# A gated cross-attention and FFN kernel: the order of the work of its last slot and its closing part

## The edit

The change touches the last slot and what follows it. On TensorE, the out projection of tile 30 moves behind an up piece and a quarter of a down; the values of tile 31 are computed ahead of the last quarter of tile 27's down; the first quarter of tile 29's down is placed ahead of the out projection of tile 31 and the second quarter behind it. Tile 29's down goes to the bank `mix_ps` instead of `tr_a`, tile 30's to `tr_a` instead of `mix_ps`, and tile 31's to `k_ps` (first 256 columns) and `score_ps[1]` (last 256 columns), one half of the columns after the other. The last output is formed and stored in two column halves. A down of tile 29 or 31 now also waits for the low parts of the hidden values by its own blocks. The lists of ScalarE, VectorE and GpSimd are put in another order; on VectorE the out projection's sum and the row statistics of tile 30 come ahead of the low parts of three of tile 31's four probability blocks. The removed `closing_slot` lists are those printed above and are left out of the diff here.

```diff
--- before
+++ after
@@ -362,6 +362,11 @@
             def store(t, i):
                 sp.wait_ge(out_ready, t + 1)
                 sp.dma_start(out[bass.ds(t, 1), :, :], out_sb[i % 2][:, :]).then_inc(out_free[i % 2], 16)
+
+            def store_half(i):
+                cols = slice(i * (D // 2), (i + 1) * (D // 2))
+                sp.wait_ge(out_ready, NT + i)
+                sp.dma_start(out[NT - 1, :, cols], out_sb[1][:, cols]).then_inc(out_free[1], 16)
 
             def last_transposes():
 
@@ -494,10 +499,12 @@
             for t in range(6, NT - 1):
                 slot(t)
             last_transposes()
-            for i in range(LAG):
+            for i in range(LAG - 1):
                 store(NT - LAG + i, i)
             for i in range(2):
-                sp.wait_ge(out_free[i], 16 * (NT // 2 + 1))
+                store_half(i)
+            for i in range(2):
+                sp.wait_ge(out_free[i], 16 * (NT // 2 + 1 + i))
 
 
         @block.tensor
@@ -564,21 +571,25 @@
                         last = nc.tensor.matmul(dst[:, half], w, ft[i][:, C + c, :], start=False, stop=(c == C - 1))
                 last.then_inc(up_done, 1)
 
-            def ffn_down(t, blocks, dst):
+            def ffn_down(t, blocks, dst, cols=slice(0, 512)):
 
                 i = t // 2 % 2
                 if 0 in blocks and dst is mix_ps:
                     pe.wait_ge(attn_ready, min(2 * NT, 2 * (t + LAG) + 2))
                 for m in blocks:
-                    if t % 2 == 0 and m % 2 == 0:
+                    if (t % 2 == 0 or t > NT - LAG) and m % 2 == 0:
                         pe.wait_ge(hlo_ready, UP * (t - t % 2) + m // 2 + 1)
                     if t == 0:
                         pe.wait_ge(tern_ready, (NU + m) // 2 + 1)
                     row = slice(m * R + t % 2 * P, m * R + t % 2 * P + P)
-                    nc.tensor.matmul(dst[:, :], ht_hi[i][:, row], w2[:, m, :], start=(m == 0), stop=False)
-                    last = nc.tensor.matmul(dst[:, :], ht_lo[i][:, row], w2[:, m, :], start=False, stop=(m == M - 1))
+                    nc.tensor.matmul(dst[:, cols], ht_hi[i][:, row], w2[:, m, cols], start=(m == 0), stop=False)
+                    last = nc.tensor.matmul(dst[:, cols], ht_lo[i][:, row], w2[:, m, cols], start=False, stop=(m == M - 1))
                     if m == M - 1:
                         last.then_inc(down_done, 1)
+
+            def down_after(ready, n, t, blocks, dst, cols=slice(0, 512)):
+                pe.wait_ge(ready, n)
+                ffn_down(t, blocks, dst, cols)
 
             def square_sums(t):
 
...
@@ -916,24 +901,52 @@
             ffn_down(1, range(0, 4), mix_ps)
             for t in range(6, NT - 1):
                 slot(t)
-            closing_slot()
-
+            t, s, g = NT - 1, NT - 2, NG - 1
+            scores(t)
+            ffn_down(s - LAG, range(4, 12), mix_ps)
+            ffn_up(g, 2, 0, up_b)
+            ffn_down(s - LAG, range(12, 15), mix_ps)
+            ffn_down(s - LAG, range(15, 16), mix_ps)
+            square_sums(s - LAG)
+            project_out(s)
+            ffn_up(g, 2, 1, up_ps)
+            down_after(plo_ready, 4 * t + 1, t - LAG, range(0, 4), k_ps)
+            ffn_down(t - LAG, range(4, 8), k_ps)
+            ffn_down(t - LAG, range(8, 12), k_ps)
+            ffn_up(g, 2, 2, up_b)
+            values(t)
+            ffn_down(t - LAG, range(12, 16), k_ps)
+            ffn_up(g, 2, 3, up_ps)
+            ffn_up(g, 3, 0, up_b)
+            ffn_up(g, 3, 1, up_ps)
+            ffn_down(NT - 3, range(0, 4), mix_ps)
+            project_out(t)
+            ffn_down(NT - 3, range(4, 8), mix_ps)
+            down_after(out_ready, NT - LAG, NT - LAG, range(0, 4), k_ps)
+            ffn_up(g, 3, 2, up_b)
+            ffn_up(g, 3, 3, up_ps)
+
+            ffn_down(NT - LAG, range(4, 8), k_ps)
             last_piece(0)
+            last_piece(1)
+            last_piece(2)
             ffn_down(NT - LAG, range(8, 12), k_ps)
-            last_piece(1)
+            last_piece(3)
+            square_sums(NT - LAG)
+            ffn_down(NT - 3, range(8, 12), mix_ps)
+            last_piece(4)
+            last_piece(5)
+            last_piece(6)
+            down_after(x1_ready, NT, NT - 2, range(0, 4), tr_a)
             ffn_down(NT - LAG, range(12, 16), k_ps)
-            square_sums(NT - LAG)
-            pe.wait_ge(x1_ready, NT)
-            for n in range(2, 6):
-                last_piece(n)
-                ffn_down(NT - 3, range(4 * n - 8, 4 * n - 4), tr_a)
-            last_piece(6)
+            ffn_down(NT - 3, range(12, 16), mix_ps)
             last_piece(7)
-            pe.wait_ge(out_ready, NT - LAG)
-            ffn_down(NT - 2, range(0, 16), mix_ps)
+            ffn_down(NT - 2, range(4, 8), tr_a)
+            ffn_down(NT - 2, range(8, 12), tr_a)
+            ffn_down(NT - 2, range(12, 16), tr_a)
+            down_after(out_ready, NT - LAG + 1, NT - 1, range(0, 16), k_ps, slice(0, D // 2))
             square_sums(NT - 2)
-            pe.wait_ge(out_ready, NT - 2)
-            ffn_down(NT - 1, range(0, 16), tr_a)
+            down_after(relu_ready, UP * NT - 1, NT - 1, range(0, 16), score_ps[1], slice(D // 2, D))
 
 
         @block.scalar
...
@@ -1390,12 +1362,68 @@
             squares(1, 0, 2)
             for t in range(6, NT - 1):
                 slot(t)
-            closing_slot()
-            for j in range(2):
-                for f in range(UP):
-                    relu(NG, j, f, score_ps[1 + (UP * j + f) % 3])
-                    halves(NG, j, f)
-                    squares(NG, j, f)
+            t, s, g = NT - 1, NT - 2, NG - 1
+            halves(g, 1, 3)
+            exps(t, 0)
+            probs_hi(t, 0)
+            squares(g, 1, 3)
+            exps(t, 1)
+            probs_hi(t, 1)
+            exps(t, 2)
+            probs_hi(t, 2)
+            exps(t, 3)
+            relu(g, 2, 0, up_b)
+            halves(g, 2, 0)
+            normed_hi(s)
+            probs_hi(t, 3)
+            relu(g, 2, 1, up_ps)
+            relu(g, 2, 2, up_b)
+            halves(g, 2, 1)
+            squares(g, 2, 0)
+            attention_hi(t)
+            halves(g, 2, 2)
+            relu(g, 2, 3, up_ps)
+            squares(g, 2, 1)
+            relu(g, 3, 0, up_b)
+            squares(g, 2, 2)
+            halves(g, 2, 3)
+            squares(g, 2, 3)
+            halves(g, 3, 0)
+            relu(g, 3, 1, up_ps)
+            halves(g, 3, 1)
+            normed_hi(t)
+            squares(g, 3, 0)
+            relu(g, 3, 2, up_b)
+            relu(g, 3, 3, up_ps)
+            halves(g, 3, 2)
+            squares(g, 3, 1)
+            squares(g, 3, 2)
+            halves(g, 3, 3)
+            squares(g, 3, 3)
+            relu(NG, 0, 0, score_ps[1])
+            halves(NG, 0, 0)
+            relu(NG, 0, 1, score_ps[2])
+            relu(NG, 0, 2, score_ps[3])
+            halves(NG, 0, 1)
+            halves(NG, 0, 2)
+            squares(NG, 0, 0)
+            squares(NG, 0, 1)
+            squares(NG, 0, 2)
+            relu(NG, 0, 3, score_ps[1])
+            halves(NG, 0, 3)
+            relu(NG, 1, 0, score_ps[2])
+            halves(NG, 1, 0)
+            squares(NG, 0, 3)
+            relu(NG, 1, 1, score_ps[3])
+            squares(NG, 1, 0)
+            halves(NG, 1, 1)
+            squares(NG, 1, 1)
+            relu(NG, 1, 2, score_ps[1])
+            halves(NG, 1, 2)
+            relu(NG, 1, 3, score_ps[2])
+            halves(NG, 1, 3)
+            squares(NG, 1, 2)
+            squares(NG, 1, 3)
 
 
         @block.vector
@@ -1515,6 +1543,15 @@
                 dve.wait_ge(out_free[j % 2], 16 * (2 * g - 1 + j // 2))
                 nc.vector.scalar_tensor_tensor(out=out_sb[j % 2][:, :], in0=src[:, :], scalar=h_gain[:, j % 2:j % 2 + 1],
                                                in1=x1[j][:, :], op0=ALU.mult, op1=ALU.add).then_inc(out_ready, 1)
+
+            def last_out(i):
+
+                cols = slice(i * (D // 2), (i + 1) * (D // 2))
+                dve.wait_ge(down_done, NT + i)
+                dve.wait_ge(hgain_ready, NT // 2)
+                dve.wait_ge(out_free[1], 16 * (NT // 2))
+                nc.vector.scalar_tensor_tensor(out=out_sb[1][:, cols], in0=score_ps[i][:, cols], scalar=h_gain[:, 1:2],
+                                               in1=x1[3][:, cols], op0=ALU.mult, op1=ALU.add).then_inc(out_ready, 1)
 
             def hidden_mean_square(g, j):
                 n = pairs_before(g, j)
...
@@ -2069,13 +2085,31 @@
             x_lo(7)
             for t in range(6, NT - 1):
                 slot(t)
-            closing_slot()
+            t, s, g = NT - 1, NT - 2, NG - 1
+            score_tops(t)
+            probs_lo(t, 0)
+            hidden_mean_square(g, 2)
+            ffn_out(g, 2, mix_ps)
+            x1_out(s, 2)
+            x1_stats(s, 2)
+            probs_lo(t, 1)
+            probs_lo(t, 2)
+            normed_lo(s)
+            probs_lo(t, 3)
+            attention(t, 0)
```

(64 more changed lines are left out.)

## What the kernel has to compute

```python
x = x + tanh(g_xattn) * attention(layernorm(x), ctx)      # q, k with rms_norm; out projection
h = square(relu(einsum('bsd,hd->bsh', layernorm(x), w1))) # w1, w2: ternary weights
hn = h * rsqrt(mean(h * h, axis=-1) + eps)
x = x + tanh(g_ffn) * einsum('bsh,dh->bsd', hn, w2)
```

## The kernel as it stood

| what | before |
|---|---|
| time, median of 3 runs | 927.48 us (927.08 to 929.34) |
| the profiled execution's own time | 927.75 us |
| its span in the profile | 926.0 us |
| TensorE (PE) busy | 881.6 us (95%) |
| ScalarE (ACT) busy | 800.3 us (86%) |
| VectorE (DVE) busy | 711.8 us (77%) |
| GpSimd (POOL) busy | 561.8 us (61%) |
| granted TensorE clock, mean | 0.989 of full speed |

### One profiled run, no edit

One profiled execution on the slowest core, in us unless ns is written; L12 is line 12 of the kernel. 1 busy time (PEld: TensorE's weight loads), 2 busy tenths in 40 slices (PEclk: granted clock), 3 DMA queues, 4 the chain that ended last, 5 costly groups with the idle time before them and its releaser, 6 DMA issues.

```text
span 926.0 us, 22335 instructions
## 1 busy us (share of the span) xinstructions
PE 881.6 (95%) x7557; PEld 523.8 (57%) x7557; DVE 711.8 (77%) x1545; ACT 800.3 (86%) x1608; POOL 561.8 (61%) x616
## 2 busy tenths in 40 slices
PE   4787799999999999999999999999999999999998
PEld 2343365555656666555656666565566665556664
DVE  5999999988788787878788787878788787866301
ACT  4998999898998888899898888989988888989673
POOL 2421256577667666667677666667677666656674
PEclk9998899999999999999999999999999999999999
DMA  7786957567666766666677665676667555765210
GB/s 290 221 198 137 180 132 120 103 128 134 123 121 126 131 116 103 120 126 128 123 128 127 124 113 110 123 127 122 120 131 131 115 120 108 122 109 89 62 24 34
DMA packets 319745, 115.76 MB, mean 125 GB/s; under 512 B 305168, under 2 KB 305168, under 8 KB 318096
## 3 DMA queue, kind: packets, MB, share of 16 engines
q1 hardware_dynamic: 319632, 114.34, 62.7%
HBM read 30.67 MB, written 8.39 MB: 42 GB/s over the span
## 4 chain that ended last, share of the span: by engine, by line
PE 84%; ACT 4%; DVE 4%; DMA 4%; issue 3%; SPq 0%; POOL 0%; DVEq 0%; ACTq 0%; POOLq 0%
PE mix_pair L578 11%; PE mix_pair L579 11%; PE up_pair L563 11%; PE up_pair L564 11%; PE score_pair L516 5%; PE score_pair L517 5%; PE score_pair L518 5%; PE mix_pair L516 3%; PE mix_pair L517 3%; PE mix_pair L518 3%; PE score_ps L516 3%; PE score_ps L517 3%; PE score_ps L518 3%; PE score_pair L643 2%; DMA pt<-p_rows 2%
## 5 line engine op out<-in xcount | busy, mean ns | idle before, releaser
L563 PE MATMUL up_pair<-ft,w 128*128 128x256 f16 x960 | 214.5, 272 | 3.1 <-DMA ft<-x_rows 2.4
L564 PE MATMUL up_pair<-ft,w 128*128 128x256 f16 x960 | 214.6, 273 | 0.0
L2136 POOL TENSOR_TENSOR big<-h_sb,big 128x512 f16<-128x512 f32 x128 | 154.4, 1206 | 51.4 <-ACT h_sb L1005 32.6
L578 PE MATMUL mix_pair<-w,big 128*128 128x512 bf16 x480 | 182.2, 380 | 0.0
L579 PE MATMUL mix_pair<-w,big 128*128 128x512 bf16 x480 | 181.9, 379 | 0.0
L2146 POOL TENSOR_TENSOR hh_sum<-hh_sum,hh_sb 128x512 f32<-128x512 f32 x112 | 142.7, 1274 | 31.0 <-ACT hh_sb L1023 30.6
L2091 POOL TENSOR_TENSOR ln_rstd<-ln_in,minus_half 128x1 f32<-128x1 f32 x64 | 46.5, 726 | 127.8 <-issue 104.4
L563 PEld LDWEIGHTS up_pair<-ft,w 128*128 128x128 bf16 x960 | 93.7, 98 | 20.0 <-DMA ft<-x_rows 3.4
L564 PEld LDWEIGHTS up_pair<-ft,w 128*128 128x128 bf16 x960 | 93.8, 98 | 15.8
L1065 ACT ACTIVATE score_pair<-score_pair,exp_bias,exp_scale 128x128 f32<-128x128 f32 x256 | 93.6, 429 | 1.8 <-DVE exp_bias L1592 1.7
L1065 ACT ACTIVATE score_ps<-score_ps,exp_bias,exp_scale 128x128 f32<-128x128 f32 x256 | 94.3, 440 | 0.0
(11 more groups left out here) (229 smaller groups left out, 2282.9 us busy)
## 6 DMA issues: line engine op xcount, KB each, us to landing
x_sb<-in_x SPq DMA_DIRECT2D x32, 256.0 KB, 3.4
ctx_sb<-in_ctx_t SPq DMA_DIRECT2D x32, 256.0 KB, 3.4
out<-out_sb SPq DMA_DIRECT2D x32, 256.0 KB, 3.4
big<-in_w_fc_t SPq DMA_DIRECT2D x4, 1024.0 KB, 5.3
big<-in_w_proj_t SPq DMA_DIRECT2D x4, 1024.0 KB, 5.3
pt<-p_rows SPq DMA_TRANSPOSE x128, 3.2
big<-in_wq_t SPq DMA_DIRECT2D x1, 1024.0 KB, 7.7
big<-in_wk_t SPq DMA_DIRECT2D x1, 1024.0 KB, 9.9
```

The lines of the kernel that those rows point to most:

```text
L563: nc.tensor.matmul(dst[:, half], w, ft[i][:, c, :], start=(c == 0), stop=False)
L564: last = nc.tensor.matmul(dst[:, half], w, ft[i][:, C + c, :], start=False, stop=(c == C - 1))
L578: nc.tensor.matmul(dst[:, :], ht_hi[i][:, row], w2[:, m, :], start=(m == 0), stop=False)
L2136: nc.gpsimd.tensor_tensor(ht_lo[i][:, rows], h_sb[k % 3][:, :], ht_hi[i][:, rows], ALU.subtract).then_inc(hlo_ready, 1)
```

## On the chip

Run time stayed within half a per cent, down by 0.32%.

After the change the kernel took 924.67 us (median of 11 runs, 922.54 to 927.93), and 927.58 us before it (11 runs, 925.99 to 929.34). The ratio is 0.9968, with a 95% interval of 0.9954 to 0.9982: about 3.0 us less, between 1.7 and 4.3 us. The forecast was 924.3 us.

The account below looks back on a forecast made before the run. TensorE was taken to bound the closing part: 2.8 us of idle time, about 0.35 us of VectorE's last pass and 0.1 us of store, less 0.2 us, summed to 3.1 us. Predicted: 924.3 us, 8 in 10 between 922.9 and 926.8.

Parts of the forecast that it names:

- The idle times vanish: Closing part, TensorE: work fills the waits of 1.05 and 1.96 us, all but 0.1 to 0.3 us; 2.8 us gained.
- The first wait, for the transposed attention: Ahead of tile 31's out projection: 8.8 us of work against a 6.9 us chain, so the 1.05 us vanish.
- The second wait, for the transposed normed rows: Behind tile 31's out projection: 8.8 us of work against an 8.9 us chain; of 1.96 us, 0.1 to 0.3 stay.
- Work placed where TensorE waits removes the idle time: Closing part: quarter downs of 1.75 us each fill TensorE's waits without adding columns; 2.8 us of idle time goes.
- The tail gives 0.45 us: Kernel's end, last output in column halves: VectorE's last pass about 0.35 us shorter, the last store about 0.1 us.
- the store's term: Last store at the kernel's end: of its 2.5 us from issue to end, about 0.1 us goes.
- The late transpose of the probability blocks costs 0.2 us: Tile 31's attention: blocks transposed some 3 us later, about as its values reach TensorE; 0.2 us charged against the gain.
- The way to the slower side, ScalarE and GpSimd behind in the last pieces: Last eight pieces: with the late transpose, TensorE held 4 us or more, time 929 us; any slower result got 0.07.

## Afterwards

### Why the prediction was right, and what it left out

The main cause of the measured 3.0 us (0.32%): TensorE lost 1.05 us and 1.96 us of idle time ahead of two matmul groups of the last tile, because quarters of downs (8 matmuls, 1.7 us each) now stand where it waited and ScalarE's and GpSimd's lists were reordered to keep up. It got 0.19 us of new idle time, and the tail behind its last matmul became 0.69 us shorter. From the last score matmul to the end the profiled executions show 82.16 us before and 78.58 us after.

1. *The idle times vanish: about 2.8 us.* Right in the sum, 2.82 us. The first wait, for the transposed attention, needed less than forecast. The forecast put three up pieces and two quarter downs against it, 8.8 us of work for a chain of 6.9 us. With the first quarter of tile 29 taken out again there was still no wait: the quarter of tile 27 with the three up pieces, 7.0 us of matmuls, was enough. The second wait, for the transposed normed rows, was forecast to keep 0.1 to 0.3 us, from a chain of 8.9 us and 8.8 us of work behind the read of the projection. TensorE had none, but with nothing to spare: the work was 885.90 - 877.42 = 8.5 us, and the rows' transposing DMA, issued at 882.76 us, took 3.1 us to land. The DMA issues, before and then after:

```profile
880.24 1.79 SPq L346 DMA_TRANSPOSE ft<-x_rows  x1
```

```profile
882.76 1.33 SPq L346 DMA_TRANSPOSE ft<-x_rows  x1
```

   So the chain took 8.4 us. ScalarE took the rows up at once (before, 0.4 us late), the DMA took 3.1 us and not 3.3 us, and VectorE's pass for the low part took 0.90 us and not 0.69 us. Both terms of the forecast were too long, and that they cancelled is luck: with a chain of 8.9 us and this work 0.4 us of wait would have stayed, more than the range that the forecast gave. With the two quarters of tile 29 put back behind the square sums, 1.57 us of this wait came back and the closing stretch was 1.42 us longer, so it is the quarters that fill it.

2. *Work placed where TensorE waits removes the idle time.* This step was missing a condition, and it is the weak one. The forecast counted what TensorE has to do while it waits, and took the new order of the other engines' lists only as a risk. With TensorE's new order and the halved tail, but the old lists of ScalarE, VectorE and GpSimd, the closing stretch took 81.55 us: of the 3.58 us only 0.61 us were left, the worth of the tail. Two places carry this:
   - With two quarter downs ahead of it, an up piece's relu comes later than the normed rows of tile 31. In the old list ScalarE does that relu first. With this one line moved, the rows waited from 883.25 to 885.39 us, TensorE idled 2.18 us, and the stretch took 80.60 us, 2.02 us more. Before the change the same order cost only about 0.4 us, since the relu and the rows came at nearly the same time: GpSimd had the rows ready at 877.61 + 0.77 = 878.38 us, and ScalarE took them up at 878.79 us. The page Perfetto Trace Analysis of the Trainium skill (section "Tensor Engine Instruction") calls the execution FIFOs of ScalarE, VectorE and GpSimd strict, and the trace agrees: ScalarE was idle for 4.62 us ahead of that relu with the rows ready in the last 1.56 us of it. The two lines of before:

```profile
877.61 0.77 POOL L2094 TENSOR_SCALAR x1n<-x,ln_in,ln_rstd 128x512 f32<-128x512 f32 x1 [0.18 <-POOL ln_rstd L2091]
```

```profile
878.79 0.62 ACT L942 ACTIVATE x_rows<-x1n 128x512 f16<-128x512 f32 x1
```

   - The square sums of tiles 28 and 29 moved behind four up pieces. With the old lists of the last eight pieces ScalarE stopped 4.23 us at the first fourth power, and TensorE waited 0.42 and 0.64 us for banks; the stretch took 79.75 us, 1.17 us more.

3. *The tail gives 0.45 us.* The mechanism was right and the store's term too small. VectorE's last pass shrank by 0.27 us (forecast 0.35) and the store from issue to end by 0.42 us (forecast 0.1), 0.69 us in all. With the last down, pass and store whole again the stretch was 0.62 us longer and the time behind the last matmul 3.34 us, as before the change. The half matmuls cost TensorE less than 0.1 us (0.69 - 0.62 = 0.07 us); the forecast had put nothing.

4. *The late transpose of the probability blocks costs 0.2 us.* It came as late as forecast and cost nothing. The last block's transpose was issued 12.7 us behind the last scores before, 16.2 us after, and the values' first matmul still had no idle time ahead of it. The last issue before, the last issue after, and that matmul:

```profile
856.54 1.23 SPq L355 DMA_TRANSPOSE pt<-p_rows  x1
```

```profile
862.20 1.23 SPq L355 DMA_TRANSPOSE pt<-p_rows  x1
```

```profile
864.73 0.18 PE L673 MATMUL mix_pair<-v_both,pt 128*128 128x33 f16 x1
```

5. *The way to the slower side, ScalarE and GpSimd behind in the last pieces.* It did not happen: 0.19 us of TensorE's time. But the chain that ended last runs through both engines between 884 and 914 us after the change, so little was to spare. These are five pieces of it (start, its own time, what):

```profile
891.73 1.12 POOL big L2170
893.02 1.17 POOL big L2170
894.26 0.69 ACT h_sb L1009
...
902.79 1.16 POOL big L2170
903.95 1.24 POOL hh_sum L2180
```

The forecast of 3.1 us is nearer to the timed 3.0 us than its terms are to the trace: the tail was put 0.24 us too small, 0.2 us was charged for a transpose that cost nothing, and the trace shows 3.58 us. With an interval of 1.7 to 4.3 us the close match is partly luck.

What stays open is the difference between the two measures. For the kernel with the old order of ScalarE's and GpSimd's work on the last eight pieces alone, the trace gives 2.4 us less than before and the timed ratio 0.8 us (at most 2.0). Parts of the closing stretch with the same lists agree within 0.05 us between kernels, but no kernel was profiled twice, so a single closing stretch may flatter by half a microsecond or more.

### What to carry to other kernels

When work is moved on the engine that bounds a stretch, follow what each other engine's list now waits for first: a line that cost 0.4 us in its old place cost 2.0 us once the bounding engine did other work ahead of its releaser. The fill on TensorE and the order on ScalarE are one change: without the new lists the fill was worth nothing, and with the new lists but without the two quarters of tile 29 2.2 of the 3.6 us stayed. The new lists without any of the fill were not run. Where equal code ahead of the change spreads more than the effect, measure from a common event just ahead of the change to the end, and undo the parts one at a time.

### What the runs showed that was not expected

The part ahead of the change, the same code in all seven kernels, ended between 842.70 and 848.20 us. In the two traces compared first the 2.2 us are there at 192 us already. The mean granted clock was 1.00 of full speed from 200 to 840 us and from 845 to 920 us in all seven traces, and below that only in the first 200 us, where the two kernels that came first (842.70 us) have 0.98 and the one that came last (848.20 us) has 0.94. Stretches of the setup part show different mean granted clocks of TensorE: in this order, the kernel before, after, and that with the tail whole, each from 60 to 100 us (busy times by engine, then the clock as a share of full speed, then DMA):

```profile
60.00:100.00 40.00, 31.62 (x265) 14.76 (x255) 36.65 (x84) 35.05 (x69) 10.24 (x14) 0.87 0.72 162
```

```profile
60.00:100.00 40.00, 30.41 (x226) 13.95 (x227) 35.25 (x79) 34.52 (x67) 8.12 (x11) 0.83 0.73 153
```

```profile
60.00:100.00 40.00, 29.70 (x268) 14.70 (x269) 38.35 (x90) 37.14 (x73) 10.27 (x14) 0.96 0.76 167
```

The first store of the last of these was issued at 190.65 us, against 191.79 and 193.97 us, in the order of the clocks. Among 35 timed runs of the kernel before, time and granted clock go together too (correlation -0.71): the fastest took 924.78 us at 0.993, the slowest 931.22 us at 0.987. That the clock causes the offset was not tested.
